# A decoder layer on eight cores: first loads joined or halved, fewer matmuls ahead of the first transposes, and half of a reciprocal given to GpSimd

## The chip, the cores and the metric

The kernel runs on the 8 cores of one Trainium2 chip, one batch element per core, with no exchange between them. The metric is the device time of the slowest core in microseconds (us). A profiled execution also gives, for each core, its span: the time from its first instruction to its last.

## What is computed

One layer for x of shape 128 x 256 per core, in three stages that each add to x:

```python
x = x + attn(layernorm(x), codes * scales, ...) + bo   # 16 heads of 128; q, k, v, o weights
                                                       # = 4-bit codes times a scale per 32 rows
x = x + wkv(time_decay, time_first, layernorm(x), ctx)
x = x + ffn(layernorm(x), ...)                         # 1 shared expert and 7 routed, top 3
```

The second stage is a recurrence over the 128 positions, channel by channel (256 channels), with k the normalised x and v the context:

```python
y_t = (e1 * aa + e2 * v_t) / (e1 * bb + e2)            # aa, bb: decayed sums of e^k v and e^k
```

The kernel makes the two decayed sums with a scan each, adds the own term (`den` and `num`), and multiplies `num` by 1/`den`.

## The kernel before

Weights arrive in 28 loads of 128 x 1024 float32 (512 KB), into 14 stage buffers `w_st`, all issued by SyncE (SP) on one queue. The first 16 are attention weights, in the order Q, K, V of head group 0, Q and K of group 1, V of group 1, O of group 0 and so on; the last 12 are the experts'. A stage buffer is reused once its reader is done.

Attention weights are codes. TensorE spreads a row of scales over 32 rows by a matmul with a 0/1 matrix `spread` (`spread_scales`, L702), and VectorE multiplies the codes by it in two halves of 512 columns (`scale`, L484). The scales lie in two tables, `sc_raw[0]` for loads 0 to 7 and `sc_raw[1]` for loads 8 to 15. ScalarE rounds each table to the matmul's format (L386, L397) and the other engines make the rest that the rounding left (`low_scales` L475 on VectorE, L328 on GpSimd).

V and expert weights are further split in a high part (ScalarE, `high_part` L356) and a low part (GpSimd, `low_part` L288), since v and the experts are made by three fast matmuls each (L679), the last of them with the low part. Q and K projections (`project_T`, L715) take the scaled weights whole.

Every engine runs a list written by hand. At the start:

- SP issues table 0, x, load 0, the constants `cst`, loads 1 and 2, table 1, loads 3 and 4, `row` (a bias row, broadcast), then the rest.
- VectorE: `spread`'s first columns, statistics of x (L457), low scales (L475), the rest of the layernorm (L460, L462, then `lnx` L466), then `scale` of Q, K, V.
- TensorE: `WARM_START` = 8 matmuls of the identity that are thrown away (L770), the two spreads of load 0 (L702), `WARM_X1` = 10 more thrown away (L776), the transposes of `lnx` (L686), the spreads of K and V, the Q projection.
- ScalarE: the cast of table 0, copies of the transposed x, the high part of V 0, the cast of table 1 (L397), then the exponentials of head group 0 (`softmax_exp(0)`, L367).
- GpSimd: constants, rstd (L283, a power of -0.5), `spread`'s other columns, the low part of V 0, x + `row` (L324), low scales of table 1 (L328), then low parts.

A float32 matmul of 128 x 128 shows as two pieces in the profile, so 10 of them are x20.

In the recurrence VectorE runs: scan of e^k (L576), `den` for both channel halves in PSUM (L579), scan of e^k v (L581), reciprocal of half 0 (L584), `num` (L587), y of half 0 (L593), reciprocal of half 1 (L591), y of half 1. TensorE takes each half of y (L844) as it comes. GpSimd at that time runs past_e * ctx and own_e * ctx (L339, L341), low parts 5 and 6 of the experts, and then the power for the third layernorm's rstd (L283), of which VectorE makes `half_r` (L601) ahead of the gate's logits `lg` (L615).

Of the kernel before, what the change touches and what calls it, by code (L numbers as in the profile page):

```python
# [11 lines left out]
P = 128  # L12
# [19 lines left out]
TABLE = FFN // 2  # L32

HS = 3
STAGE = 14
# [18 lines left out]

WARM_START, WARM_X1, WARM_X2, WARM_KEYS = 8, 10, 8, 13
EPS = 1e-5
# [29 lines left out]

def decoder_layer(nc, x_in, ctx_in, weights, scales, consts, rows, out):
    with ExitStack() as stack:
# [10 lines left out]
        def tiles(t):  # L99
            return t.rearrange("p (k c) -> p k c", k=KT)  # L100

        x = sb("x", [P, D])
        ctxT = sb("ctxT", [P, KT, S])
        cst = sb("cst", [P, C_ALL])
        row = sb("row", [P, R_ALL])
        ident = sb("ident", [P, P])
        spread = sb("spread", [P, P // 2, BLK], F32R)
        sc_raw = [sb(f"sc_raw{i}", [P, HALF]) for i in range(2)]
        sc = [sb(f"sc{i}", [P, HALF], F32R) for i in range(2)]
# [58 lines left out]

        x_ld, ctx_ld, cst_ld, row_ld = (sem(n) for n in ("x_ld", "ctx_ld", "cst_ld", "row_ld"))
        sc_ld = [sem(f"sc_ld{i}") for i in range(2)]  # L170
        w_ld = [sem(f"w_ld{i}") for i in range(STAGE)]
# [19 lines left out]
            "x_kept", "keys_psum", "past_s", "own_s", "past_v", "own_v"))  # L191
        sum_e, sum_ev, num_s, den_s, rec_s, y_s, y_psum = (sem(n) for n in (
            "sum_e", "sum_ev", "num_s", "den_s", "rec_s", "y_s", "y_psum"))

# [13 lines left out]
        def stage(i):  # L208

            return w_st[i % STAGE]  # L210

        def loaded(eng, i):
            eng.wait_ge(w_ld[i % STAGE], 16 * (i // STAGE + 1))

# [38 lines left out]
        @block.sync  # L253
        def _(sp):
            sp.dma_start(sc_raw[0][:], scales[0]).then_inc(sc_ld[0], 16)
            sp.dma_start(x[:], x_in).then_inc(x_ld, 16)
            for i in range(FFN + NFFN):

                last = i - STAGE
                if last >= 0:  # L260
                    g, m = LOADS[last]
                    sp.wait_ge(*{Q: (q_psum, g + 1), K: (k_psum, g + 1), V: (w_lo, g + 1 + (g == NG - 1) * LOW_V3),
                                 O: (wo_psum, g + 1)}[m])
                sp.dma_start(stage(i)[:], weights[i]).then_inc(w_ld[i % STAGE], 16)
                if i == 0:
                    sp.dma_start(cst[:], consts).then_inc(cst_ld, 16)
                elif i == 2:
                    sp.dma_start(sc_raw[1][:], scales[1]).then_inc(sc_ld[1], 16)
                elif i == 4:
                    sp.dma_start(row[:], rows.broadcast_to([P, R_ALL])).then_inc(row_ld, 16)  # L270
                elif i == load_of(2, V):
                    sp.dma_start(ctxT[:], ctx_in).then_inc(ctx_ld, 16)
            sp.wait_ge(out_s, 1)
            sp.dma_start(out, x[:]).then_inc(stored, 16)
            sp.wait_ge(stored, 16)


        @block.gpsimd
        def _(pool):
            def rstd_of(k):  # L280

                pool.wait_ge(ln_ve, k + 1)
# [24 lines left out]
            pool.tensor_tensor(spread[:, SPREAD_0:], spread_over(ident[:, SPREAD_0:P // 2], BLK),
                               spread_over(ident[:, P // 2 + SPREAD_0:], BLK), ALU.add).then_inc(spread_rest, 1)
# [12 lines left out]

            low_part(0)
            pool.wait_ge(row_ld, 16)
            pool.tensor_tensor(x[:], x[:], row[:, R_BO:R_BO + D], ALU.add).then_inc(x_bo, 1)  # L324
            u = slice(P // 2, P)
            pool.wait_ge(sc_hi, 2)
            pool.wait_ge(x_bo, 1)
            pool.tensor_tensor(sc[1][u], sc_raw[1][u], sc[1][u].bitcast(F32), ALU.subtract).then_inc(sc_lo1, 1)  # L328
            pool.wait_ge(sc_lo1, 1)
            low_part(1)  # L330
            low_part(2)
            low_parts(0, LOW_V3)
# [15 lines left out]
        def _(act):  # L348
# [35 lines left out]
            act.activation(warm[:], mhalf[:], ACT.Exp)  # L384
            act.wait_ge(sc_ld[0], 16)
            act.copy(sc[0][:], sc_raw[0][:]).then_inc(sc_hi, 1)  # L386
# [8 lines left out]
            high_part(0)  # L395
            act.wait_ge(sc_ld[1], 16)
            act.copy(sc[1][:], sc_raw[1][:]).then_inc(sc_hi, 1)  # L397
# [54 lines left out]
        def _(dve):  # L452
# [24 lines left out]
            def scale(g, m):  # L477

                c = load_of(g, m)
                loaded(dve, c)  # L480
                for k in range(2):
                    dve.wait_ge(bc_psum, 2 * c + k + 1)
                    half = stage(c)[:, k * HALF:(k + 1) * HALF]
# [36 lines left out]
            def outputs(n):  # L520
# [10 lines left out]
                              spread_over(ident[:, P // 2:P // 2 + SPREAD_0], BLK), add).then_inc(spread_first, 1)  # L531
            dve.wait_ge(x_ld, 16)
            layernorm(0, x[:], lambda: None, low_scales)
            scale(0, Q)
# [31 lines left out]
            def centred():  # L566
# [11 lines left out]
            dve.wait_ge(own_s, 1)  # L578
            dve.tensor_tensor(den_ps, before(sum_e_ps), own_e[:], add).then_inc(den_s, 1)  # L579
            dve.wait_ge(past_v, 1)  # L580
            dve.tensor_tensor_scan(flat(sum_ev_ps), flat(decay_ps), flat(past_ev), 0.0, mult,  # L581
                                   add).then_inc(sum_ev, 1)
            dve.wait_ge(den_s, 1)
            dve.reciprocal(dinv[:, 0], den_ps[:, 0]).then_inc(rec_s, 1)  # L584
# [4 lines left out]
            for ct in range(KT):  # L589
                if ct:  # L590
                    dve.reciprocal(dinv[:, ct], den_ps[:, ct]).then_inc(rec_s, 1)  # L591
                dve.wait_ge(rec_s, ct + 1)
                dve.tensor_tensor(y[:, ct], num_ps[:, ct], dinv[:, ct], mult).then_inc(y_s, 1)  # L593
# [353 lines left out]
```

## Time and profile before

| | us |
|---|---|
| time, median of 3 runs | 90.6 (90.5 to 90.88) |
| time of the profiled execution | 91.0 |
| span of its slowest core (7) | 88.9 |
| spans of the other cores | 87.1, 87.3, 88.7, 87.1, 87.5, 87.0, 88.5 (cores 0 to 6) |
| busy: TensorE matmul, VectorE, ScalarE, GpSimd | 81.4, 57.4, 38.7, 47.9 |

2.1 us of the profiled execution lie around the span. TensorE is busy for 92% of it, so the time is lost and won by what TensorE's list waits for, and by matmuls in that list that nobody needs. The eight cores do the same work and differ only in what reaches them and when.

### The profile page before, as it was taken

The numbers are of one execution on the slowest core, as the hardware profiler recorded it, in microseconds if no ns is written. First come the engines' busy times: TensorE is split into PE (matmuls) and PEld (weight loads), VectorE is DVE, ScalarE is ACT, GpSimd is POOL, SyncE is SP. The second block draws the span as 40 slices with busy tenths as digits, with TensorE's granted clock in tenths as the row PEclk, the third lists the DMA queues.
The fourth block names the chain that finished last, engine by engine and source line by source line (L and its number), as shares of the span: only waits on it lengthen the run. The fifth ranks groups of instructions, "written<-read, shape, count | busy, mean of one in ns | idle before, by whom it ended". The sixth has DMA issues, their size and how long they took to land.

```text
span 88.9 us, 1453 instructions; the slowest of 8 cores (87.0 to 88.9 us)
## 1 busy us (share of the span) xinstructions
PE 81.4 (92%) x495; PEld 71.5 (80%) x495; DVE 57.4 (64%) x126; ACT 38.7 (44%) x91; POOL 47.9 (54%) x42
## 2 busy tenths in 40 slices
PE   2969999999889999999999989999879999999980
PEld 2959999889769899899999849868568677988970
DVE  2167049868969958498782963347946899537540
ACT  6020041526342706138978649619612833532500
POOL 4007930693072002800799999527997999980000
PEclk9999999999999999999999999999999999999999
DMA  1879899999999999999961797610000000000001
GB/s 19 231 191 262 261 322 368 288 343 320 347 326 348 348 306 335 322 308 310 295 212 48 179 245 217 269 44 0 0 0 0 0 0 0 0 0 0 0 7 59
DMA packets 5046, 15.85 MB, mean 178 GB/s; under 512 B 688, under 2 KB 1200, under 8 KB 5040
## 3 DMA queue, kind: packets, MB, share of 16 engines
q1 hardware_dynamic: 5040, 15.77, 57.1%
q8 instruction: 4, 0.07, 0.4%
q14 instruction: 2, 0.02, 0.1%
HBM read 15.64 MB, written 0.13 MB: 177 GB/s over the span
## 4 chain that ended last, share of the span: by engine, by line
PE 68%; DVE 18%; issue 4%; DMA 4%; ACT 1%; POOL 1%; DVEq 0%; ACTq 0%
PE q_ps L715 8%; PE bc_ps L702 7%; PE w_ps L758 7%; PE w_ps L679 6%; PE k_ps L715 6%; PE v_ps L679 5%; PE w_ps L776 4%; DMA sc_raw<-scales 4%; DVE w_st L484 4%; PE t_ps L748 4%; PE s_ps L732 4%; PE q_ps L679 3%; PE bc_ps L679 3%; PE k_ps L679 2%; DVE h L647 1%
## 5 line engine op out<-in xcount | busy, mean ns | idle before, releaser
L484 DVE TENSOR_TENSOR w_st<-w_st,bc_ps 128x512 f32<-128x512 f32 x26 | 16.6, 681 | 2.0 <-PE bc_ps L702 1.8
L702 PE MATMUL bc_ps<-sc,spread 128*128 128x512 f32 x26 | 9.8, 459 | 1.5 <-DVE w_st L484 0.8
L288 POOL TENSOR_TENSOR w_s2l<-w_st,w_s2h 128x1024 fp32r<-128x1024 f32 x2 | 4.8, 2380 | 7.8 <-ACT w_s2h L356 7.8
L367 ACT ACTIVATE s_ps<-s_ps,nmx 128x128 f32<-128x128 f32 x14 | 4.8, 339 | 9.4 <-DVE nmx L502 8.5
L715 PEld LDWEIGHTS q_ps<-xnf,w_st 128*128 128x128 f32 x64 | 7.8, 192 | 0.3
L758 PE MATMUL w_ps<-w_st,oT 128*128 128x256 f32 x32 | 7.9, 379 | 0.0
L715 PEld LDWEIGHTS k_ps<-xnf,w_st 128*128 128x128 f32 x64 | 7.7, 192 | 0.3
L715 PE MATMUL q_ps<-xnf,w_st 128*128 128x128 f32 x64 | 7.8, 275 | 0.0
L715 PE MATMUL k_ps<-xnf,w_st 128*128 128x128 f32 x64 | 7.8, 275 | 0.0
L288 POOL TENSOR_TENSOR w_s1l<-w_st,w_s1h 128x1024 fp32r<-128x1024 f32 x2 | 4.8, 2381 | 4.2 <-ACT w_s1h L356 4.2
L288 POOL TENSOR_TENSOR w_s0l<-w_st,w_s0h 128x1024 fp32r<-128x1024 f32 x2 | 4.8, 2397 | 3.3 <-ACT w_s0h L356 3.3
L758 PEld LDWEIGHTS w_ps<-w_st,oT 128*128 128x128 f32 x32 | 5.7, 190 | 0.6
L702 PEld LDWEIGHTS bc_ps<-sc,spread 128*128 128x128 f32 x26 | 4.2, 200 | 2.2 <-issue 2.2
L766 PE MATMUL bc_ps<-sc,spread 128*128 128x512 f32 x21 | 5.4, 405 | 0.0
L770 PE MATMUL bc_ps<-ident 128*128 128x128 f32 x16 | 3.8, 431 | 1.7 <-POOL ident L298 1.7
L283 POOL TENSOR_TENSOR rstd<-veps,mhalf 128x1 f32<-128x1 f32 x3 | 1.7, 557 | 6.6 <-DVE veps L462 6.6
L288 POOL TENSOR_TENSOR w_s4l<-w_st,w_s4h 128x1024 fp32r<-128x1024 f32 x1 | 2.4, 2387 | 5.3 <-ACT w_s4h L356 5.3
L770 PEld LDWEIGHTS bc_ps<-ident 128*128 128x128 f32 x16 | 3.5, 331 | 1.7 <-POOL ident L298 1.7
L288 POOL TENSOR_TENSOR w_s3l<-w_st,w_s3h 128x1024 fp32r<-128x1024 f32 x2 | 4.8, 2397 | 0.0
L766 PEld LDWEIGHTS bc_ps<-sc,spread 128*128 128x128 f32 x21 | 3.9, 188 | 0.8
L776 PEld LDWEIGHTS w_ps<-ident 128*128 128x128 f32 x20 | 4.3, 318 | 0.2
L776 PE MATMUL w_ps<-ident 128*128 128x128 f32 x20 | 4.1, 399 | 0.0
(261 smaller groups left out, 203.2 us busy)
## 6 DMA issues: line engine op xcount, KB each, us to landing
w_st<-weights SPq DMA_DIRECT2D x28, 512.0 KB, 13.1
sc_raw<-scales SPq DMA_DIRECT2D x2, 256.0 KB, 7.4
row<-rows SPq DMA_DIRECT2D x1, 135.0 KB, 11.8
x<-x_in SPq DMA_DIRECT2D x1, 128.0 KB, 3.6
ctxT<-ctx_in SPq DMA_DIRECT2D x1, 128.0 KB, 15.9
out<-x SPq DMA_DIRECT2D x1, 128.0 KB, 1.7
cst<-consts SPq DMA_DIRECT2D x1, 33.0 KB, 6.8
```

Of the source, the lines that this page charges most:

```text
L288: pool.tensor_tensor(lo[:], whole(i)[:], hi[:].bitcast(F32), ALU.subtract).then_inc(w_lo, 1)
L367: a = act.activation(at, at, ACT.Exp, bias=nmx[:, i:i + 1], accum_out=rsum[:, i:i + 1])
L484: dve.tensor_tensor(half, half, spread_banks(c)[k][:], mult).then_inc(row_mul, 1)
L679: mm = pe.matmul(out_, l[a], r[b], start=start and n == i == 0, stop=stop and n == len(passes) - 1 and i == len(pairs) - 1)
L702: pe.matmul(spread_banks(c)[k][:], lhs, sc[c // TABLE][:], start=True, stop=True).then_inc(bc_psum, 1)
L715: mm = pe.matmul(ps[:, i * S:(i + 1) * S], w[:, at:at + DH], xnf[:, kt], start=kt == 0, stop=kt == KT - 1)
L732: mm = pe.matmul(scores_at(g, i), qT[:, i], kT[:, i], start=True, stop=True)
L748: mm = pe.matmul(o[:, i - some.start], v_sb[g % 2][:, i], pT[:, i], start=True, stop=True)
L758: mm = pe.matmul(w_ps[:, 0:D], oT[g % 2][:, i], w[:, at[i]:at[i] + D], start=False, stop=g == NG - 1 and i == GH - 1)
L766: pe.matmul(bc_ps[1][:], lhs, sc[0][:], start=True, stop=True)
L770: pe.matmul(bc_ps[1][:, 0:P], ident[:], ident[:], start=True, stop=True)
L776: pe.matmul(w_ps[:, 0:P], ident[:], ident[:], start=True, stop=True)
```

## The change

1. SP: x and table 0 come as one load `first` (128 x 768). Loads 0 and 1 come as two halves of 512 columns each, with a semaphore per half, which `scale` waits for half by half. `cst` follows behind load 1. Table 1 is joined with `row` (now stored for all 128 partitions) as `second` (128 x 782) and issued behind load 4, where `row` was alone; table 1 was behind load 2.
2. `WARM_START` goes from 8 to 11, `WARM_X1` from 10 to 2.
3. In the first layernorm the low scales are made behind the statistics (as `meanwhile`), not between them.
4. `den` is made in two halves: half 1 goes to SBUF (`y[:, 1]`), half 0 to PSUM as before. GpSimd raises half 1 to the power of -1, behind `own_ev`; VectorE's second reciprocal is gone.

```diff
-WARM_START, WARM_X1, WARM_X2, WARM_KEYS = 8, 10, 8, 13
+WARM_START, WARM_X1, WARM_X2, WARM_KEYS = 11, 2, 8, 13
...
-            sp.dma_start(sc_raw[0][:], scales[0]).then_inc(sc_ld[0], 16)
-            sp.dma_start(x[:], x_in).then_inc(x_ld, 16)
-            for i in range(FFN + NFFN):
+            sp.dma_start(first[:], first_in).then_inc(first_ld, 16)
+            for i in range(HALVED):
+                for k in range(2):
+                    at = slice(k * HALF, (k + 1) * HALF)
+                    sp.dma_start(stage(i)[:, at], weights[i][:, at]).then_inc(half_ld[i][k], 16)
+            sp.dma_start(cst[:], consts).then_inc(cst_ld, 16)
+            for i in range(HALVED, FFN + NFFN):
...
+                if i == load_of(1, K):
+                    sp.dma_start(second[:], second_in).then_inc(second_ld, 16)
...
             low_part(0)
-            pool.wait_ge(row_ld, 16)
+            pool.wait_ge(second_ld, 16)
...
+            pool.wait_ge(den_s, 1)
+            pool.tensor_tensor(dinv[:, 1], y[:, 1], mone[:].broadcast_to([P, S]), ALU.pow).then_inc(rec_p, 1)
             low_parts(LOW_X2, LOW_Y)
             rstd_of(2)
...
             high_part(0)
-            act.wait_ge(sc_ld[1], 16)
+            act.wait_ge(second_ld, 16)
             act.copy(sc[1][:], sc_raw[1][:]).then_inc(sc_hi, 1)
...
                 for k in range(2):
+                    if c < HALVED:
+                        dve.wait_ge(half_ld[c][k], 16)
                     dve.wait_ge(bc_psum, 2 * c + k + 1)
...
-            layernorm(0, x[:], lambda: None, low_scales)
+            layernorm(0, x[:], low_scales)
...
-            dve.tensor_tensor(den_ps, before(sum_e_ps), own_e[:], add).then_inc(den_s, 1)
+            dve.tensor_tensor(y[:, 1], sum_e_ps[:, 1, 0:S], own_e[:, 1], add).then_inc(den_s, 1)
+            dve.tensor_tensor(den_ps[:, 0], sum_e_ps[:, 0, 0:S], own_e[:, 0], add).then_inc(den_s, 1)
...
             for ct in range(KT):
-                if ct:
-                    dve.reciprocal(dinv[:, ct], den_ps[:, ct]).then_inc(rec_s, 1)
-                dve.wait_ge(rec_s, ct + 1)
+                dve.wait_ge((rec_s, rec_p)[ct], 1)
                 dve.tensor_tensor(y[:, ct], num_ps[:, ct], dinv[:, ct], mult).then_inc(y_s, 1)
```

SP's list at the start, before and now (`w_st` are the weight loads):

```order
L255 DMA sc_raw<-scales 128x512
L256 DMA x<-x_in 128x256
L264 DMA w_st<-weights 128x1024
L266 DMA cst<-consts 128x66
L264 DMA w_st<-weights 128x1024 x2
L268 DMA sc_raw<-scales 128x512
L264 DMA w_st<-weights 128x1024 x2
L270 DMA row<-rows 128x270
L264 DMA w_st<-weights 128x1024 x5
```

```order
L260 DMA first<-first_in 128x768
L264 DMA w_st<-weights 128x512 x4
L265 DMA cst<-consts 128x66
L273 DMA w_st<-weights 128x1024 x3
L275 DMA second<-second_in 128x782
L273 DMA w_st<-weights 128x1024 x5
```

Table 1 moved from behind the third weight load to behind the fifth. GpSimd's list from the context products on, before and now:

```order
L339 TENSOR_TENSOR past_ev<-past_e,ctxT 128x2x128
L341 TENSOR_TENSOR own_ev<-own_e,ctxT 128x256
L288 TENSOR_TENSOR w_s9l<-w_st,w_s9h 128x1024
L288 TENSOR_TENSOR w_s10l<-w_st,w_s10h 128x1024
L283 TENSOR_TENSOR rstd<-veps,mhalf 128x1
```

```order
L345 TENSOR_TENSOR past_ev<-past_e,ctxT 128x2x128
L347 TENSOR_TENSOR own_ev<-own_e,ctxT 128x256
L350 TENSOR_TENSOR dinv<-y,mone 128x128
L293 TENSOR_TENSOR w_s9l<-w_st,w_s9h 128x1024
L293 TENSOR_TENSOR w_s10l<-w_st,w_s10h 128x1024
L288 TENSOR_TENSOR rstd<-veps,mhalf 128x1
```

The new power stands ahead of two low parts and of the power that makes rstd. VectorE's list from the first scan to the third layernorm, before and now:

```order
L576 SCALAR_TENSOR_TENSOR v_ps<-q_ps,past_e 128x258
L579 TENSOR_TENSOR bc_ps<-v_ps,own_e 128x256
L581 SCALAR_TENSOR_TENSOR t_ps<-q_ps,past_ev 128x258
L584 RECIPROCAL dinv<-bc_ps 128x128
L587 TENSOR_TENSOR bc_ps<-t_ps,own_ev 128x256
L593 TENSOR_TENSOR y<-bc_ps,dinv 128x128
L591 RECIPROCAL dinv<-bc_ps 128x128
L593 TENSOR_TENSOR y<-bc_ps,dinv 128x128
L457 BN_STATS st<-s_ps 128x6
```

```order
L588 SCALAR_TENSOR_TENSOR v_ps<-q_ps,past_e 128x258
L592 TENSOR_TENSOR y<-v_ps,own_e 128x128
L593 TENSOR_TENSOR bc_ps<-v_ps,own_e 128x128
L595 SCALAR_TENSOR_TENSOR t_ps<-q_ps,past_ev 128x258
L598 RECIPROCAL dinv<-bc_ps 128x128
L601 TENSOR_TENSOR bc_ps<-t_ps,own_ev 128x256
L605 TENSOR_TENSOR y<-bc_ps,dinv 128x128 x2
L466 BN_STATS st<-s_ps 128x6
```

The two products y now stand next to each other, with no reciprocal between them.

## Rows read from the trace of the kernel before

**Rows 1.** Cores: span in us, mean granted TensorE clock (1 is full).
```profile
core 7: 88.9 us, clock 1.000
```

**Rows 2.** Chain of waits of core 7: start us, us, what.
```profile
6.19 1.19 PE bc_ps L702 x2
7.38 3.94 PE w_ps L776 x20
11.31 0.22 PE k_ps L686 x2
...
12.46 1.79 PE q_ps L715 x16
```

**Rows 3.** Chain of waits of core 1, the same warming.
```profile
7.10 2.40 PE w_ps L776 x20
```

**Rows 4.** Timeline of core 7: start us, us, engine, line, operation, out<-in, idle before.
```profile
1.69 3.79 PE L770 MATMUL bc_ps<-ident 128*128 128x128 f32 x16 [1.69 <-POOL ident L298]
...
7.11 0.41 DVE L466 TENSOR_SCALAR lnx<-x,mv,rstd 128x256 f32<-128x256 f32 x1 [0.67 <-POOL rstd L283]
...
13.84 0.69 DVE L484 TENSOR_TENSOR w_st<-w_st,v_ps 128x512 f32<-128x512 f32 x1
...
16.11 0.62 ACT L397 CAST sc<-sc_raw 128x512 fp32r<-128x512 f32 x1
...
18.74 0.30 PEld L679 LDWEIGHTS v_ps<-w_s0l,xnTh 128*128 128x128 f32 x2 [0.17 <-POOL w_s0l L288]
...
19.52 0.34 ACT L367 ACTIVATE s_ps<-s_ps,nmx 128x128 f32<-128x128 f32 x1 [2.80 <-DVE nmx L502]
...
21.88 0.68 DVE L490 SCALAR_TENSOR_TENSOR qT<-q_ps,bq 128x512 f32<-128x512 f32 x1
```

**Rows 5.** Core 7: issue of load 2 on SP's queue (timeline).
```profile
3.10 0.43 SPq L264 DMA_DIRECT2D w_st<-weights  x1
```

**Rows 6.** Core 7: DMA issues of that moment; the last number is us to landing.
```profile
w_st<-weights SPq DMA_DIRECT2D x1, 512.0 KB, 10.7
```

**Rows 7.** Chain of waits of core 0: load 1, from issue to landing.
```profile
2.63 8.00 DMA w_st<-weights
```

**Rows 8.** Timeline of core 4: GpSimd waits for `row`, VectorE for load 5.
```profile
18.78 0.73 POOL L324 TENSOR_TENSOR x<-x,row 128x256 f32<-128x256 f32 x1 [1.98 <-DMA row<-rows]
...
21.11 1.28 DVE L484 TENSOR_TENSOR w_st<-w_st,bc_ps 128x512 f32<-128x512 f32 x2 [0.35 <-DMA w_st<-weights]
```

**Rows 9.** Timeline of core 0: first exponential, last addition.
```profile
17.54 0.34 ACT L367 ACTIVATE s_ps<-s_ps,nmx 128x128 f32<-128x128 f32 x1 [2.71 <-DVE nmx L502]
...
84.37 0.42 DVE L661 TENSOR_TENSOR x<-w_ps,x 128x256 f32<-128x256 f32 x1 [1.20 <-PE w_ps L679]
```

**Rows 10.** Timeline of core 7: last addition.
```profile
86.36 0.42 DVE L661 TENSOR_TENSOR x<-w_ps,x 128x256 f32<-128x256 f32 x1 [1.20 <-PE w_ps L679]
```

**Rows 11.** Timeline of core 7, recurrence to gate.
```profile
61.16 0.74 POOL L341 TENSOR_TENSOR own_ev<-own_e,ctxT 128x256 f32<-128x256 f32 x1
...
61.87 2.39 POOL L288 TENSOR_TENSOR w_s9l<-w_st,w_s9h 128x1024 fp32r<-128x1024 f32 x1
...
63.69 0.95 DVE L591 RECIPROCAL dinv<-bc_ps 128x128 f32<-128x128 f32 x1
...
64.22 2.34 POOL L288 TENSOR_TENSOR w_s10l<-w_st,w_s10h 128x1024 fp32r<-128x1024 f32 x1
64.67 0.29 DVE L593 TENSOR_TENSOR y<-bc_ps,dinv 128x128 f32<-128x128 f32 x1
...
67.32 0.55 POOL L283 TENSOR_TENSOR rstd<-veps,mhalf 128x1 f32<-128x1 f32 x1 [0.76 <-DVE veps L462]
...
67.73 0.51 PE L856 MATMUL t_ps<-cst,pT 128*128 128x7 f32 x4
67.84 2.40 POOL L288 TENSOR_TENSOR w_s11l<-w_st,w_s11h 128x1024 fp32r<-128x1024 f32 x1
...
68.28 0.22 DVE L615 SCALAR_TENSOR_TENSOR lg<-t_ps,rstd,row 128x7 f32<-128x7 f32 x1
```

More of the change, by code:

```diff
@@ L32 @@
 TABLE = FFN // 2
+HALVED = 2
 HS = 3
@@ L84, in down_load, with decoder_layer @@
     return DOWN_AT[e // 2]
-def decoder_layer(nc, x_in, ctx_in, weights, scales, consts, rows, out):
+def decoder_layer(nc, first_in, consts, second_in, ctx_in, weights, out):
     with ExitStack() as stack:
@@ L100, in tiles @@
             return t.rearrange("p (k c) -> p k c", k=KT)
-        x = sb("x", [P, D])
+        first = sb("first", [P, D + HALF])
+        second = sb("second", [P, HALF + R_ALL])
+        cst = sb("cst", [P, C_ALL])
+        x, sc_raw = first[:, 0:D], [first[:, D:], second[:, 0:HALF]]
+        row = second[:, HALF:]
         ctxT = sb("ctxT", [P, KT, S])
-        cst = sb("cst", [P, C_ALL])
-        row = sb("row", [P, R_ALL])
         ident = sb("ident", [P, P])
         spread = sb("spread", [P, P // 2, BLK], F32R)
-        sc_raw = [sb(f"sc_raw{i}", [P, HALF]) for i in range(2)]
         sc = [sb(f"sc{i}", [P, HALF], F32R) for i in range(2)]
@@ L115, in decoder_layer @@
         mhalf, veps = sb("mhalf", [P, 1]), sb("veps", [P, 1])
+        mone = sb("mone", [P, 1])
         warm = sb("warm", [P, 1])
@@ L166, in decoder_layer @@
         up_ps, hT_ps, lg_ps = [q_ps, k_ps, *bc_ps], [t_ps, s_ps, v_ps], t_ps
-        x_ld, ctx_ld, cst_ld, row_ld = (sem(n) for n in ("x_ld", "ctx_ld", "cst_ld", "row_ld"))
-        sc_ld = [sem(f"sc_ld{i}") for i in range(2)]
+        first_ld, cst_ld, second_ld, ctx_ld = (sem(n) for n in ("first_ld", "cst_ld", "second_ld", "ctx_ld"))
+        half_ld = [[sem(f"half_ld{i}{k}") for k in range(2)] for i in range(HALVED)]
         w_ld = [sem(f"w_ld{i}") for i in range(STAGE)]
@@ L191, in decoder_layer @@
             "x_kept", "keys_psum", "past_s", "own_s", "past_v", "own_v"))
-        sum_e, sum_ev, num_s, den_s, rec_s, y_s, y_psum = (sem(n) for n in (
-            "sum_e", "sum_ev", "num_s", "den_s", "rec_s", "y_s", "y_psum"))
+        sum_e, sum_ev, num_s, den_s, rec_s, rec_p, y_s, y_psum = (sem(n) for n in (
+            "sum_e", "sum_ev", "num_s", "den_s", "rec_s", "rec_p", "y_s", "y_psum"))
         centre_s, x2c_s, half_s = (sem(n) for n in ("centre_s", "x2c_s", "half_s"))
@@ L212, in loaded @@
         def loaded(eng, i):
-            eng.wait_ge(w_ld[i % STAGE], 16 * (i // STAGE + 1))
+            eng.wait_ge(w_ld[i % STAGE], 16 * (i // STAGE + (i % STAGE >= HALVED)))
         def parts_of(i):
@@ L264, in _ @@
                 sp.dma_start(stage(i)[:], weights[i]).then_inc(w_ld[i % STAGE], 16)
[L265 to L270, printed above, removed]
+                if i == load_of(1, K):
+                    sp.dma_start(second[:], second_in).then_inc(second_ld, 16)
                 elif i == load_of(2, V):
@@ L295, in _ @@
             pool.memset(mhalf[:], -0.5).then_inc(pool_cst, 1)
+            pool.memset(mone[:], -1.0)
             pool.memset(tri[:], 1.0).then_inc(pool_cst, 1)
@@ L384, in _ @@
             act.activation(warm[:], mhalf[:], ACT.Exp)
-            act.wait_ge(sc_ld[0], 16)
+            act.wait_ge(first_ld, 16)
             act.copy(sc[0][:], sc_raw[0][:]).then_inc(sc_hi, 1)
@@ L479, in scale @@
                 c = load_of(g, m)
-                loaded(dve, c)
+                if c >= HALVED:
+                    loaded(dve, c)
                 for k in range(2):
+                    if c < HALVED:
+                        dve.wait_ge(half_ld[c][k], 16)
                     dve.wait_ge(bc_psum, 2 * c + k + 1)
@@ L531, in _ @@
                               spread_over(ident[:, P // 2:P // 2 + SPREAD_0], BLK), add).then_inc(spread_first, 1)
-            dve.wait_ge(x_ld, 16)
-            layernorm(0, x[:], lambda: None, low_scales)
+            dve.wait_ge(first_ld, 16)
+            layernorm(0, x[:], low_scales)
             scale(0, Q)
@@ L582, in _ @@
                                    add).then_inc(sum_ev, 1)
-            dve.wait_ge(den_s, 1)
+            dve.wait_ge(den_s, 2)
             dve.reciprocal(dinv[:, 0], den_ps[:, 0]).then_inc(rec_s, 1)
@@ L928 @@
     cols += [a["L0_ffn_gate_w"].reshape(KT, P, NE).transpose(1, 0, 2).reshape(P, KT * NE)]
+    scales = np.concatenate([scales, scales], 1)
+    rows = np.concatenate([a["L0_attn_bo"], a["L0_ffn_gate_b"], a["L0_ffn_biases"]])
     shared = {
+        "consts": np.concatenate(cols, 1),
+        "second_in": np.concatenate([scales[1], np.tile(rows, (P, 1))], 1),
         "weights": np.concatenate([att, ffn]),
-        "scales": np.concatenate([scales, scales], 1),
-        "consts": np.concatenate(cols, 1),
-        "rows": np.concatenate([a["L0_attn_bo"], a["L0_ffn_gate_b"], a["L0_ffn_biases"]])[None],
     }
     shared = {k: np.ascontiguousarray(v) for k, v in shared.items()}
-    arrays = [{"x_in": np.ascontiguousarray(a["x"][b]),
+    arrays = [{"first_in": np.concatenate([a["x"][b], scales[0]], 1),
                "ctx_in": np.ascontiguousarray(a["ctx_2048"][b].reshape(S, KT, P).transpose(2, 1, 0)),
@@ L943 @@
     out = nc.dram_tensor("out", (S, D), mb.dt.from_np(a["x"].dtype), kind="ExternalOutput").ap()
-    decoder_layer(nc, t["x_in"], t["ctx_in"], t["weights"], t["scales"], t["consts"], t["rows"], out)
+    decoder_layer(nc, t["first_in"], t["consts"], t["second_in"], t["ctx_in"], t["weights"], out)
     r = run_bass_kernel_spmd(nc, arrays, core_ids=list(range(NB)))
```

## The prediction

> **What bounds the kernel now.** I read the cores first, then the chain of waits of the slowest, then the timeline at its start, and last the landings. The slowest core spans 88.9 us at a mean granted clock of 1.000 [rows 1], and its last addition starts at 86.36 [rows 10]. The profiled execution took 91.0, so 4.64 us lie behind (and around) that addition. The three timed runs have a median of 90.6, which is 0.4 less than the profiled one; I sum against 91.0 and take 0.4 off at the end.
>
> At the start, the chain of core 7 is TensorE's own list: two spreads, then 3.94 us of discarded matmuls, the transposes at 11.31 and the Q projection at 12.46 [rows 2]. The layernorm's output had been ready since 7.11 + 0.41 = 7.52 [rows 4]. So 3.8 us of discarded work stand in the way. On core 1 the same 20 pieces took 2.40 us [rows 3]. The Q projection's 16 pieces of the same shape take 1.79 us, 0.112 each [rows 2]; the first warming needs 3.79 for 16, over 0.2 each [rows 4]. So although the granted clock reads full, TensorE starts at half of its 2.4 GHz and comes to full speed at a moment that differs from core to core: late on core 7, early on core 1. That moment spreads the cores.
>
> Is the rest rigid? From the first exponential to the last addition it is 86.36 - 19.52 = 66.84 us on core 7 [rows 4, 10] and 84.37 - 17.54 = 66.83 on core 0 [rows 9]. Whatever moves the start moves the end by as much.
>
> **The discarded matmuls.** Three more (6 pieces at about 0.21) lengthen the first batch to about 6.5, when the two spreads can start anyway: VectorE's low scales now come behind the statistics, so they end near 6.4 instead of 6.05, and `lnx` ends near 6.85, as the 0.7 of low scales no longer stand ahead of the statistics but beside GpSimd's power. The spreads then take until 7.4 at half speed. Two discarded matmuls instead of ten take 4 pieces, 0.85 at half speed, 0.45 at full. The transposes go at 7.5 to 8.3 instead of 11.3, the Q projection at 9 to 9.6 instead of 12.46. **On TensorE's list this is a gain of about 2.9 us on core 7**, and the 0.7 us pause that the first batch left before the spreads is closed.
>
> **What is late next.** Three things come by DMA and don't move with it.
> - Load 1 (K) lands at 2.63 + 8.00 = 10.63 on core 0 [rows 7]. Halves let the first half be scaled while the second lands, which saves one half's 0.6 there at most.
> - Load 2 (V): 3.10 + 10.7 = 13.8 on core 7 [rows 5, 6], exactly when its V weights are scaled, 13.84 [rows 4]. The change puts as many bytes ahead of it as before. From there the low part of V reaches TensorE at 18.74 with 0.17 of idle [rows 4], so this path hardly moves on core 7. Only the scores, which wait for K, come about 0.55 earlier there, and qT at 21.88 with them. This bound gives a last addition at 86.36 - 0.55 = 85.8.
> - Table 1 now rides in `second`, which ends at the same byte of the queue as `row` did. On core 4 GpSimd had to wait for `row` until 18.78 [rows 8]; cores 3 and 6 show 18.74. Before, ScalarE cast table 1 at 16.11 [rows 4]. **Behind this wait in ScalarE's list stand the exponentials of group 0**, and behind them VectorE's probabilities and qT. So the first exponential can't start before 18.75 + 0.62 less an overlap of 0.07 = 19.3, against 19.52 on core 7 and 17.54 on core 0 before. Last addition: 19.3 + 66.84 = 86.1. It may be better, as `second` has whole rows and no broadcast, or worse, as it is 391 KB in one load; by the spread of the landings I give it 1 us down and 0.3 up.
>
> Load 5 holds VectorE at 21.11 on core 4 [rows 8], whose span of 87.5 is 1.4 less than core 7's; so 86.36 - 1.4 = 85.0 is the floor of all this. Front: 86.1 - 86.36 = **-0.2**, bounds -1.4 and +0.3. The wish of 2.9 us shrinks to that because the late core's transposes stood only just ahead of its DMAs. GpSimd's wait for `second` (x + `row`, low scales of table 1) ends where it ended before: zero.
>
> **The recurrence.** VectorE drops a reciprocal (0.95) between its two products y, and issues one more addition, 0.2. Half 1 of y could be ready at about 63.9 instead of 64.67; TensorE's matmuls for half 0 fill the time to 64.35, so the transposed x could come 0.7 earlier. But the gate's logits at 68.28 need two things, TensorE's product (67.73 + 0.51) and the rstd that GpSimd starts at 67.32, with only 0.76 of idle ahead of it [rows 11]. GpSimd is busy from 61.16 with `own_ev` and two low parts until 66.56; the new power stands ahead of both low parts. With d for its cost, start to start, rstd can't start before 66.56 + d. **The tail moves by d - 0.76**, and at best by -0.67.
>
> What is d? The trace has a power of one column only: from 67.32 to the next start at 67.84, 0.52. Plain work: 256 columns from 61.16 to 61.87, 0.71; 1024 columns from 61.87 to 64.22, 2.35 [rows 11]. That is 2.1 ns a column and 0.16 fixed. Lower end: 0.52 + 127 x 0.0021 = 0.79. Upper end: if the 0.36 that a power costs beyond the fixed part recur in each column, 128 x 0.36 = 46 us. I take 1.0, twice the plain price per column over the 0.52, since all other rows of this engine are a fixed piece and a small slope. **Tail: 1.0 - 0.76 = +0.25.** Even the lower end gives no gain. The low parts behind it have over 5 us until TensorE uses them.
>
> The GPSIMD Engine Reference of the Trainium skill (section 3.1) gives about 12 cycles per element for loops that branch on data; taken for a power, that would put d near 1.8, an estimate from that page. No row here shows it, and the price of rival 2 is worked out without it.
>
> **Sum:** 91.0 - 0.2 + 0.25 = 91.05, less the 0.4 between the profiled execution and the median: 90.65, **90.7**.
>
> **Rivals.**
> 1. *The DMAs are early and the front gain shows.* Loads 2 and `second` land on all cores as on the better ones (core 0's `row` wait was none). The floor is then load 5: 85.0. That is 91.0 - 1.4 + 0.25 - 0.4 = 89.5; halfway, 89.9. For it: landings scatter by 2 us from core to core, and one execution is all I saw. Against: the slowest of eight cores counts, and three had `row` at 18.74 or later.
> 2. *The power is dear (slower).* It stands ahead of GpSimd's two low parts and rstd, and costs the whole time d - 0.76. From d = 1.25 the kernel is slower by over 0.5%. At five times the plain slope d is 0.52 + 127 x 0.0105 = 1.85, tail +1.1, time 91.5; at 2.5 us, 92.2. For it: one column of power takes over twice what a plain one does. Against: nothing in the trace but the form of the other rows.
> 3. *The change doesn't do what it says:* TensorE doesn't reach full speed sooner, since it idles more once the ten matmuls are gone. The Q and K projections at half speed would take 3.6 each instead of 1.8, from 9.6 to 16.8, against 12.46 + 1.79 + 1.79 = 16.04 before; the front is then 0.8 later, time 91.6. TensorE: Matmul & The Clock Gate of the Trainium skill (Part 1) says that the clock is set by how busy the array has lately been, which speaks for this rival; the rows show only that cores 1 and 7 differ, not what an idle stretch costs.
>
> **Chances.** Forecast (90.3 to 91.0) 0.38; rival 1, 0.27; rival 2, 0.30; rival 3, 0.05. The range from 89.8 to 92.2 leaves out the far ends of rivals 1 and 2. About 0.5% (0.45 us) is what a measurement can tell here: faster 0.29, within it 0.38, slower 0.33.
>
> **What would show it.** The transposes at 7.5 to 8.3 on all cores and the cores' ends drawn together; ScalarE idle ahead of the cast of table 1 with the DMA named as releaser, and the first exponential right behind it; VectorE's second y at about 63.9 in core 7's count; no idle on GpSimd ahead of the last rstd. It would be wrong if the first exponential still waits for VectorE's maximum on every core, if the slowest core's Q projection is later than 10, or if rstd again has idle ahead of it.

## The result, and the profile after

The changed kernel takes 116.0 us (median of six runs, 108.68 to 116.41); the kernel before took 90.7 beside it (six runs, 89.74 to 91.11). In four of the six, cores of one die or both were granted less of TensorE's clock than the others, down to 0.78, as can happen to any kernel on eight cores, so the ratio **1.203 [1.191, 1.215]** (in brackets its 95% interval), like every ratio and median of an experiment below, is taken over undisturbed executions alone (108.7 and 109.1 for the changed kernel). The forecast was 90.7, range 89.8 to 92.2. It is slower by 20%, far outside.

In the profiled execution cores 4 to 7 had a granted clock of 0.78 to 0.79 and cores 0 to 3 one of 0.90 to 0.92, so I read core 2.

```profile
core 2: 106.2 us, clock 0.904
...
core 7: 114.4 us, clock 0.779
```

Where the time went stands in the costliest groups of the changed kernel's page, which is that of its slowest core, 7 (busy us, mean ns, idle before and its releaser):

```profile
L350 POOL TENSOR_TENSOR dinv<-y,mone 128x128 f32<-128x128 f32 x1 | 20.7, 20743 | 0.0
...
L856 PE MATMUL w_ps<-y,centre 128*128 128x128 f32 x8 | 1.9, 384 | 18.3 <-DVE y L605 18.3
...
L605 DVE TENSOR_TENSOR y<-bc_ps,dinv 128x128 f32<-128x128 f32 x2 | 0.6, 292 | 18.8 <-POOL dinv L350 18.8
```

One GpSimd instruction, the power, is busy for 20.7 us; VectorE waits 18.8 us for it ahead of the second `y`, and TensorE 18.3 us for VectorE. The timeline of core 2 on GpSimd, which answers to [rows 11]:

```profile
58.62 0.74 POOL L347 TENSOR_TENSOR own_ev<-own_e,ctxT 128x256 f32<-128x256 f32 x1
59.31 20.75 POOL L350 TENSOR_TENSOR dinv<-y,mone 128x128 f32<-128x128 f32 x1
80.02 2.35 POOL L293 TENSOR_TENSOR w_s9l<-w_st,w_s9h 128x1024 fp32r<-128x1024 f32 x1
82.33 2.38 POOL L293 TENSOR_TENSOR w_s10l<-w_st,w_s10h 128x1024 fp32r<-128x1024 f32 x1
84.67 0.55 POOL L288 TENSOR_TENSOR rstd<-veps,mhalf 128x1 f32<-128x1 f32 x1
```

From start to start the power takes 80.02 - 59.31 = 20.71 us. The two low parts and `rstd` follow without idle; the 0.76 of idle that stood ahead of `rstd` is gone. On VectorE and TensorE of core 2:

```profile
60.99 0.29 DVE L605 TENSOR_TENSOR y<-bc_ps,dinv 128x128 f32<-128x128 f32 x1
...
80.09 0.29 DVE L605 TENSOR_TENSOR y<-bc_ps,dinv 128x128 f32<-128x128 f32 x1 [18.81 <-POOL dinv L350]
...
80.44 1.22 PE L856 MATMUL w_ps<-y,centre 128*128 128x128 f32 x4 [18.39 <-DVE y L605]
...
85.52 0.21 DVE L627 SCALAR_TENSOR_TENSOR lg<-t_ps,rstd,second 128x7 f32<-128x7 f32 x1
...
103.63 0.43 DVE L673 TENSOR_TENSOR first<-w_ps,first 128x256 f32<-128x256 f32 x1 [1.20 <-PE w_ps L691]
```

The logits `lg` start at 85.52, 0.85 after `rstd` does. At the front, ScalarE of core 2:

```profile
16.08 0.62 ACT L406 CAST sc<-second 128x512 fp32r<-128x512 f32 x1 [2.06 <-DMA second<-second_in]
16.93 0.34 ACT L376 ACTIVATE s_ps<-s_ps,nmx 128x128 f32<-128x128 f32 x1 [0.23 <-DVE nmx L514]
```

The first exponential starts at 16.93 here, and at 17.63 on the latest core; it was 19.52 on the late core 7 and 17.54 on core 0 [rows 4, 9]. From first exponential to last addition it is 103.63 - 16.93 = 86.70, against the 66.84 of before: **19.86 us more** (19.9 to 20.2 on cores 0, 1 and 3). All of the loss is behind the first exponential, and the front is better than it was.

### The profile page after: what moved, and what is told of

It reads as the page before. It is cut to its first block, busy times and chain, and to the rows that moved or that the text cites. A ratio compares the mean times of both kernels' runs of the same rounds, so it can differ in the third digit from the quotient of the medians.

```text
span 114.3 us, 1437 instructions; the slowest of 8 cores (106.2 to 114.4 us)
## 1 busy us (share of the span) xinstructions
PE 89.6 (78%) x485; PEld 78.8 (69%) x485; DVE 56.6 (49%) x126; ACT 38.9 (34%) x91; POOL 68.9 (60%) x44
## 4 chain that ended last, share of the span: by engine, by line
PE 63%; POOL 26%; DVE 5%; issue 2%; ACT 1%; POOLq 0%; ACTq 0%; DVEq 0%
POOL dinv L350 18%; PE q_ps L727 7%; PE k_ps L727 7%; PE w_ps L770 7%; PE bc_ps L714 6%; PE w_ps L691 6%; PE v_ps L691 5%; PE bc_ps L691 4%; PE bc_ps L782 4%; PE t_ps L760 3%; PE s_ps L744 2%; POOL w_s0l L293 2%; POOL w_s10l L293 2%; POOL w_s9l L293 2%; PE bc_ps L778 2%
## 5 line engine op out<-in xcount | busy, mean ns | idle before, releaser
L350 POOL TENSOR_TENSOR dinv<-y,mone 128x128 f32<-128x128 f32 x1 | 20.7, 20743 | 0.0
L856 PE MATMUL w_ps<-y,centre 128*128 128x128 f32 x8 | 1.9, 384 | 18.3 <-DVE y L605 18.3
L856 PEld LDWEIGHTS w_ps<-y,centre 128*128 128x128 f32 x8 | 1.6, 270 | 18.6 <-DVE y L605 18.6
L714 PE MATMUL bc_ps<-sc,spread 128*128 128x512 f32 x26 | 10.3, 480 | 0.6 <-DVE w_st L496 0.5
L605 DVE TENSOR_TENSOR y<-bc_ps,dinv 128x128 f32<-128x128 f32 x2 | 0.6, 292 | 18.8 <-POOL dinv L350 18.8
L770 PE MATMUL w_ps<-w_st,oT 128*128 128x256 f32 x32 | 9.5, 437 | 0.0
L727 PEld LDWEIGHTS q_ps<-xnf,w_st 128*128 128x128 f32 x64 | 8.8, 215 | 0.7 <-issue 0.5
L727 PEld LDWEIGHTS k_ps<-xnf,w_st 128*128 128x128 f32 x64 | 8.8, 215 | 0.3
L727 PE MATMUL q_ps<-xnf,w_st 128*128 128x128 f32 x64 | 8.9, 300 | 0.0
L727 PE MATMUL k_ps<-xnf,w_st 128*128 128x128 f32 x64 | 8.9, 299 | 0.0
L778 PE MATMUL bc_ps<-sc,spread 128*128 128x512 f32 x21 | 6.2, 449 | 0.0
L714 PEld LDWEIGHTS bc_ps<-sc,spread 128*128 128x128 f32 x26 | 4.6, 217 | 1.1 <-issue 1.0
## 6 DMA issues: line engine op xcount, KB each, us to landing
w_st<-weights SPq DMA_DIRECT2D x26, 512.0 KB, 13.7
```

The costliest lines, as they stand in the source:

```text
L350: pool.tensor_tensor(dinv[:, 1], y[:, 1], mone[:].broadcast_to([P, S]), ALU.pow).then_inc(rec_p, 1)
L714: pe.matmul(spread_banks(c)[k][:], lhs, sc[c // TABLE][:], start=True, stop=True).then_inc(bc_psum, 1)
L727: mm = pe.matmul(ps[:, i * S:(i + 1) * S], w[:, at:at + DH], xnf[:, kt], start=kt == 0, stop=kt == KT - 1)
L770: mm = pe.matmul(w_ps[:, 0:D], oT[g % 2][:, i], w[:, at[i]:at[i] + D], start=False, stop=g == NG - 1 and i == GH - 1)
L778: pe.matmul(bc_ps[1][:], lhs, sc[0][:], start=True, stop=True)
L856: mm = pe.matmul(x3T_ps[:, kt * P:(kt + 1) * P], centre[:, kt != ct], y[:, ct], start=False, stop=ct == KT - 1, skip_group_check=True)
```

## The experiments

Two theories for the loss. **A:** the instruction itself is dear in each column, and the end moves by its cost d less 0.76. **B:** the loss comes from where it stands: another engine beside it, a wait, or TensorE's clock after the idle stretch. For the front the question was how much the joined loads and the shorter warming bring, and whether the wait for `second` costs what the prediction said. Ratios below are against the kernel before, timed on the same chip.

**1. The power part alone, on the kernel before.**

```
             pool.wait_ge(den_s, 1)
+            pool.tensor_tensor(dinv[:, 1], y[:, 1], mone[:].broadcast_to([P, S]), ALU.pow).then_inc(rec_p, 1)
...
-                if ct:
-                    dve.reciprocal(dinv[:, ct], den_ps[:, ct]).then_inc(rec_s, 1)
-                dve.wait_ge(rec_s, ct + 1)
+                dve.wait_ge((rec_s, rec_p)[ct], 1)
```

> The kernel before with the power alone (denominators in two halves, half 1 raised to -1 on GpSimd). Theory A (the power costs 20.7 us start to start whatever runs before it, and GpSimd has 0.76 us of idle ahead of rstd): 90.7 + 20.7 - 0.76 = 110.6 us, in an execution where no die is slowed further. Theory B (the 20.7 depend on what else was changed, such as SBUF addresses): clearly off that.

Measured, in its one execution: 109.97. On GpSimd of its slowest core (timeline of core 6):

```profile
61.15 20.74 POOL L346 TENSOR_TENSOR dinv<-y,mone 128x128 f32<-128x128 f32 x1
81.86 2.35 POOL L289 TENSOR_TENSOR w_s9l<-w_st,w_s9h 128x1024 fp32r<-128x1024 f32 x1
```

81.86 - 61.15 = 20.71 again, with the front of before. From first exponential to last addition the three cores on which load 5 landed by 19.6 take 86.65 to 86.76, which is 19.8 to 19.9 over 66.84. On the other five load 5 landed at 20.0 to 21.7, and they take 87.6 to 88.9; the longest, core 3, also has VectorE idle for 2.5 us until load 4 lands. So the loss comes whole with the power, and late loads stand on top of it.

**2. The same instruction in the same place, as a multiplication.** The computation is another one, the waits are the same.

```
-            pool.tensor_tensor(dinv[:, 1], y[:, 1], mone[:].broadcast_to([P, S]), ALU.pow).then_inc(rec_p, 1)
+            pool.tensor_tensor(dinv[:, 1], y[:, 1], mone[:].broadcast_to([P, S]), ALU.mult).then_inc(rec_p, 1)
```

> The changed kernel with the power's operation alone replaced by a multiplication, same place, same operands, so the outputs of the recurrence's half 1 are not the reference's. Theory A (the operation alone is dear, the place costs d - 0.76): d is 0.43 us, the tail moves by -0.33, so 0.3 us under e1_front: 88.5 us, and rstd follows the low part on GpSimd without idle. Theory B (the place is what hurts, through the wait and the split addition): over e1_front.

Measured: 88.68 (four executions, 88.24 to 89.17), ratio 0.981 [0.970, 0.993]. GpSimd and VectorE of core 0:

```profile
60.20 0.40 POOL L350 TENSOR_TENSOR dinv<-y,mone 128x128 f32<-128x128 f32 x1
60.55 2.39 POOL L293 TENSOR_TENSOR w_s9l<-w_st,w_s9h 128x1024 fp32r<-128x1024 f32 x1
...
65.22 0.56 POOL L288 TENSOR_TENSOR rstd<-veps,mhalf 128x1 f32<-128x1 f32 x1
```

```profile
61.87 0.49 DVE L605 TENSOR_TENSOR y<-bc_ps,dinv 128x128 f32<-128x128 f32 x2
...
64.74 0.15 DVE L471 TENSOR_SCALAR veps<-mv 128x1 f32<-128x1 f32 x1
```

With d = 0.35 both products `y` go back to back and nothing waits for GpSimd's result. From first exponential to last addition the cores take 66.31 to 66.45, that is 0.39 to 0.53 less than 66.84; d - 0.76 gives -0.41. It can't be much better, as `rstd` follows the two low parts at 65.22, though VectorE's `veps` had been there from 64.89. So the wait, the place and the extra addition cost nothing that shows: B falls for all but the clock.

**3. A quarter of the columns by the power, the rest by VectorE.**

```
+            pool.tensor_tensor(dinv[:, 1, 0:POWS], y[:, 1, 0:POWS], mone[:].broadcast_to([P, POWS]), ALU.pow).then_inc(rec_p, 1)
...
+                    dve.reciprocal(dinv[:, 1, POWS:S], y[:, 1, POWS:S]).then_inc(rec_s, 1)
```

> The changed kernel with 32 of the 128 columns of half 1 raised on GpSimd and the other 96 by VectorE's reciprocal. Theory A (each column costs 0.159 us, from (20.7 - 0.52)/127): the power takes 0.52 + 31 x 0.159 = 5.5 us, the tail moves by 4.7, time e1_front + 4.7, about 93.5. Theory B (a fixed cost of the first wide power, such as code that is loaded): still near 20 us, time about 108.

Measured, in its one execution: 94.02. GpSimd and VectorE of its slowest core, 3:

```profile
60.45 5.44 POOL L351 TENSOR_TENSOR dinv<-y,mone 128x32 f32<-128x32 f32 x1
65.85 2.35 POOL L294 TENSOR_TENSOR w_s9l<-w_st,w_s9h 128x1024 fp32r<-128x1024 f32 x1
```

```profile
62.34 0.74 DVE L606 RECIPROCAL dinv<-y 128x96 f32<-128x96 f32 x1
...
65.99 0.29 DVE L609 TENSOR_TENSOR y<-bc_ps,dinv 128x128 f32<-128x128 f32 x1 [2.91 <-POOL dinv L351]
```

From start to start 5.40 for 32 columns. With 20.71 for 128 that is (20.71 - 5.40) / 96 = **0.16 us per column**, and 5.40 - 32 x 0.16 = 0.3 fixed. One column by this gives 0.46; the row of before had 0.52. Three widths lie close to one line, which settles A. (Whether the cost also depends on the exponent or the values wasn't tried.) On core 3 the first exponential was at 18.09 and the last addition at 89.46: 71.37, which is 4.53 over 66.84; d - 0.76 = 4.64.

**And the clock?** Windows of core 2 of the changed kernel, across the power (stretch and its length; busy us and count of PE, PEld, DVE, ACT, POOL; granted clock; DMA share; GB/s):

```profile
62.00:66.00 4.00, 0.05 (x1) 0.00 (x0) 0.00 (x0) 0.00 (x0) 4.00 (x1) 0.72 0.00 0
70.00:74.00 4.00, 0.00 (x0) 0.00 (x0) 0.00 (x0) 0.00 (x0) 4.00 (x1) 0.50 0.00 0
78.00:82.00 4.00, 1.56 (x7) 1.57 (x8) 0.29 (x1) 0.31 (x1) 4.00 (x2) 0.50 0.00 0
82.00:86.00 4.00, 4.00 (x18) 3.34 (x17) 1.90 (x9) 0.48 (x3) 4.00 (x4) 0.72 0.00 0
86.00:90.00 4.00, 3.43 (x16) 2.52 (x15) 3.27 (x14) 2.83 (x7) 4.00 (x3) 1.00 0.00 0
```

In the idle stretch the granted clock goes down to 0.50, the lower of the two levels (1.2 GHz), and in the window from 86 it is back at 2.4 GHz. Yet the stretch from first exponential to last addition is 19.86 longer where d - 0.76 alone gives 19.95. TensorE's slow work stood beside GpSimd's low parts and was covered by them on this core. On core 1 it wasn't quite: the logits waited for TensorE.

```profile
85.62 0.23 DVE L627 SCALAR_TENSOR_TENSOR lg<-t_ps,rstd,second 128x7 f32<-128x7 f32 x1 [0.20 <-PE t_ps L868]
```

There it is 20.22 longer. So the clock costs at most about 0.3 of some 20 us, and what is left of B is that.

**4. The front alone:** the changed kernel with VectorE doing both reciprocals as before, and nothing on GpSimd.

```
-            pool.wait_ge(den_s, 1)
-            pool.tensor_tensor(dinv[:, 1], y[:, 1], mone[:].broadcast_to([P, S]), ALU.pow).then_inc(rec_p, 1)
...
-                dve.wait_ge((rec_s, rec_p)[ct], 1)
+                if ct:
+                    dve.reciprocal(dinv[:, ct], den_ps[:, ct]).then_inc(rec_s, 1)
+                dve.wait_ge(rec_s, ct + 1)
```

> The changed kernel with the power taken out: both denominators in one addition and two reciprocals on VectorE, as before. Everything ahead of the recurrence stays changed. Theory A (the front gained because the loads landed early and alike on all cores): in the changed kernel's profile the latest first exponential was at 17.6 us against 19.5 before, the rest is rigid, so this should take 90.7 - 1.9 = 88.8 us. Theory B (the prediction's: table 1 lands at up to 18.7 and holds the exponentials, the early landings of that one profile were luck): 90.5.

Measured: 90.71 in the profiled execution and 89.32 in another, too few for a ratio. In the profiled one a single core set the time. ScalarE and the last addition on core 5:

```profile
18.67 0.62 ACT L403 CAST sc<-second 128x512 fp32r<-128x512 f32 x1 [4.89 <-DMA second<-second_in]
19.20 0.34 ACT L373 ACTIVATE s_ps<-s_ps,nmx 128x128 f32<-128x128 f32 x1
...
86.09 0.42 DVE L670 TENSOR_TENSOR first<-w_ps,first 128x256 f32<-128x256 f32 x1 [1.20 <-PE w_ps L688]
```

This is the forecast of the front within 0.1 us (18.75, 19.3, 86.1), but on one core of eight. The other seven have their first exponential by 17.9 and spans of 86.3 to 87.3 against 88.7. The same kernel again, with more executions:

> e1_front once more, with more rounds, since only one of its executions was undisturbed. Theory A (front gain from an earlier first exponential, held on some executions by `second`): 89.3 to 89.6, between e9_cast (89.2) and before (89.7 to 90.6 here), with the slowest core the one where `second` lands last. Theory B (the front alone is worth nothing): within 0.3 of before.

89.55 (three executions, 89.52 to 90.08), ratio **0.990 [0.982, 0.998]**. The front is worth about 1%, between the two theories. The slowest core of this profile is 3, and there it isn't `second` that holds the exponential:

```profile
17.43 0.62 ACT L403 CAST sc<-second 128x512 fp32r<-128x512 f32 x1 [1.73 <-DMA second<-second_in]
18.59 0.35 ACT L373 ACTIVATE s_ps<-s_ps,nmx 128x128 f32<-128x128 f32 x1 [0.55 <-DVE nmx L511]
```

It waits for VectorE's maximum, and VectorE had stood idle for 2.37 us until load 2 (V) landed at 13.3 on this core, against 11.2 to 12.6 on the others.

**5. Is it the wait for `second`?** The front alone, with ScalarE's cast of table 1 put behind the exponentials of group 0:

```
-            act.wait_ge(second_ld, 16)
-            act.copy(sc[1][:], sc_raw[1][:]).then_inc(sc_hi, 1)
             for g in range(NG):
...
+                if g == 0:
+                    act.wait_ge(second_ld, 16)
+                    act.copy(sc[1][:], sc_raw[1][:]).then_inc(sc_hi, 1)
```

> e1_front with ScalarE's cast of table 1 moved behind the exponentials and the copy of V of head group 0, so that nothing urgent stands behind the wait for `second`. Theory A (in e1_front the slowest core is the one where `second` lands last and holds the first exponential; it was 19.2 us with `second` at 18.7 on core 5): the slowest core's first exponential comes at 17.5 or earlier, its last addition at 84.4 to 85.0, time 88.7 to 89.2, and the runs scatter less than e1_front's. Theory B (the wait is not what sets the slowest core): as e1_front, 89.3 to 90.7.

89.2 (88.70 to 89.42), ratio 0.991 [0.986, 0.995]. ScalarE of core 3, whose first exponential is the latest of the eight: it waits for VectorE's maximum and for nothing else.

```profile
17.18 0.34 ACT L373 ACTIVATE s_ps<-s_ps,nmx 128x128 f32<-128x128 f32 x1 [2.90 <-DVE nmx L512]
...
19.03 0.66 ACT L412 CAST sc<-second 128x512 fp32r<-128x512 f32 x1
```

The same was tried on the front alone by issuing `second` behind load 2, two loads earlier in the queue, and then with V's load halved too:

```
-                if i == load_of(1, K):
+                if i == load_of(0, V):
                     sp.dma_start(second[:], second_in).then_inc(second_ld, 16)
```

> e1_front with `second` issued behind load 2 instead of behind load 4. Theory A: `second` lands 3 us earlier, by 15.5, and never holds the exponentials; loads 3 and 4 land 1.2 us later, which their scalings still allow; as e9_cast, 88.7 to 89.4. Theory B (loads 3 and 4 then hold the scores of group 1): slower than e1_front, over 90.

88.92 (88.45 to 89.36), ratio 0.990 [0.985, 0.995].

```
-HALVED = 2
+HALVED = 3
```

> The best front so far (`second` behind load 2, as in e8_second2) with load 2 halved too, so that V's first half is scaled while the second lands. Theory A (V's scaling starts at load 2's landing on every core, 11.3 to 11.9): its end comes 0.5 earlier, TensorE's K projection then becomes the bound of the scores, so 0.2 to 0.5 under e8_second2: 88.5. Theory B (K and the spreads already bind): as e8_second2, 88.9.

89.1 (88.63 to 89.51), ratio **0.984 [0.977, 0.990]**; the expectation of 88.5 was a little too good. `second` is there by 13.7 at the latest in this profile, and the cores are drawn together: 86.0 to 86.6. Of the versions that compute the whole layer this has the lowest ratio to the kernel before. The three intervals overlap each other and that of the front alone (0.982 to 0.998), so what the late `second` costs on average isn't resolved.

**6. Which half of the front pays?** The shorter warming alone, on the kernel before:

```
-WARM_START, WARM_X1, WARM_X2, WARM_KEYS = 8, 10, 8, 13
+WARM_START, WARM_X1, WARM_X2, WARM_KEYS = 11, 2, 8, 13
```

> The kernel before with the discarded matmuls alone changed (11 and 2 instead of 8 and 10). Theory A (the late cores' TensorE list was the bound in front, the DMAs come next): transposes at 7.5 to 8.5 on every core, table 1 early as before, time set by load 2's or load 5's landing, 89.4. Theory B (the DMAs already were the bound): 90.6, no change.

89.66, ratio 0.998 [0.994, 1.002]: nothing that can be told from no change. The transposes did move, to 7.0 to 7.9 on all eight cores. But in the profile load 5, which landed at 22.1, holds VectorE on core 6:

```profile
22.15 1.29 DVE L484 TENSOR_TENSOR w_st<-w_st,bc_ps 128x512 f32<-128x512 f32 x2 [1.13 <-DMA w_st<-weights]
```

From first exponential to last addition this core takes 68.07, not 66.84, and it is the slowest.

The loads alone, with the old warming and low scales:

```
-WARM_START, WARM_X1, WARM_X2, WARM_KEYS = 11, 2, 8, 13
+WARM_START, WARM_X1, WARM_X2, WARM_KEYS = 8, 10, 8, 13
...
-            layernorm(0, x[:], low_scales)
+            layernorm(0, x[:], lambda: None, low_scales)
```

> e1_front with the old discarded matmuls (8 and 10) and the old place of the low scales: the loads alone are changed. Theory A: the late cores' transposes are again at about 11, the first exponential at 19 or later there, time as before, 90.6. Theory B (the joined and halved loads brought the gain through earlier landings): 89.3.

89.34 (89.14 to 89.48), ratio 0.995 [0.992, 0.998]. In that profile the transposes stood at 8.35 to 9.1 on all cores, so the late core of the first profile (11.31, [rows 2]) was absent here, whether by the new loads or by chance one profile can't tell. The loads bring 0.5% by themselves.

**7. Which of the loads?** The front alone, with `second` taken apart again: table 1 by itself, then `row` as 128 reads of one row.

```
-                    sp.dma_start(second[:], second_in).then_inc(second_ld, 16)
+                    sp.dma_start(second[:, 0:HALF], second_in).then_inc(second_ld, 16)
+                    sp.dma_start(second[:, HALF:], rows_in.broadcast_to([P, R_ALL])).then_inc(row_ld, 16)
```

> e1_front with `second` taken apart behind load 4: table 1 as one load, then `row` as the old broadcast of one row to all partitions. Theory A (the broadcast, 128 reads of the same 1 KB, held up the queue before): load 5 again lands at up to 20 to 22 us on some cores (18.1 to 19.9 with whole rows, 21.1 and 22.1 before) and the time is 0.3 to 0.8 over e1_front. Theory B (the first loads made the landings even): load 5 stays under 19, time as e1_front; table 1 lands 1 us earlier than `second`.

89.86 (89.21 to 89.95), ratio 0.990 [0.981, 0.998]. And the other way round, `second` in one piece but the first loads apart and whole as before:

```
-HALVED = 2
+HALVED = 0
...
-            sp.dma_start(first[:], first_in).then_inc(first_ld, 16)
+            sp.dma_start(first[:, D:], first_in[:, D:]).then_inc(first_ld, 16)
+            sp.dma_start(first[:, 0:D], first_in[:, 0:D]).then_inc(x_ld, 16)
```

> The new warming and list, but the old first loads (table 0 and x apart, loads 0 and 1 whole, cst behind load 0); only table 1 and `row` are joined behind load 4. Theory A (the broadcast was what held the queue): loads 0 to 2 land as before (load 2 at up to 12.5 to 13.8), load 5 under 19. Theory B (the first loads made the landings even): load 1 near 10.7 and load 2 up to 13 again, load 5 up to 21; time 0.5 over e1_front in both, since load 2 leads to V's low part.

90.1 (89.51 to 90.6), ratio 0.993 [0.987, 0.999]. The times don't part the two, so no time here shows what the broadcast costs; the landings do. Load 5 on core 3 in the two traces, its issue on SP's queue and its own entry in the DMA view (KB, us from issue to landing). With the broadcast:

```profile
6.96 0.64 SPq L273 DMA_DIRECT2D w_st<-weights  x1
...
w_st<-weights SPq DMA_DIRECT2D x1, 512.0 KB, 14.2
```

and with whole rows in one load:

```profile
6.52 0.67 SPq L269 DMA_DIRECT2D w_st<-weights  x1
...
w_st<-weights SPq DMA_DIRECT2D x1, 512.0 KB, 12.4
```

That is 21.2 against 18.9; the front alone, with the first loads of this first trace, has 19.9 and 19.1 on its latest core. On the latest core, load 5 lands at 21.1 to 22.1 in the four profiles that have the broadcast (before, the warming alone, the power alone, this one) and at 18.1 to 19.9 in the ten that don't. The number of loads in front doesn't explain it, as it is ten ahead of load 5 both in the kernel before and in the changed one; a `row` loaded apart but as whole rows wasn't tried. Halving and joining do a smaller thing: load 1 is there on the latest core by 9.8 to 10.5 in the ten profiles that have it in halves, and by 10.8 to 11.0 in the four that have it whole.

## Why the prediction was wrong

**The step that failed is the size of d**, the power's cost from start to start. I took 1.0; it is 20.71. The upper bound of 46 stood in the working, with the reasoning that the 0.36 which one column costs beyond the fixed part may recur in each, and so it nearly does: 0.16 of it recurs and 0.2 doesn't. I then dropped that end, because the other rows of GpSimd are "a fixed piece and a small slope". But those rows are sums and copies, and none of them says anything about a power. The only row with a power had one column, and a row of one column can't tell fixed from recurring cost. Rival 2 had the mechanism and the condition right (the whole of d - 0.76, slower from 1.25 on), but its price stopped at 92.2 for no reason that a row gave. With the bound kept open, as the range was meant to hold the bounds of unknown costs, it would have reached to 91.0 + 46 - 0.76 - 0.4, over 135. The sentence on the GPSIMD Engine Reference of the Trainium skill (section 3.1) came nearer than my own value, but taken for a power the trace doesn't agree with it: the estimate of 1.8 is under a tenth of the 20.71.

**The law of the tail held.** d - 0.76 was asked at three sizes: -0.41 against -0.39 to -0.53 measured (multiplication), 4.64 against 4.53 (32 columns), 19.95 against 19.86 to 20.22 (128, cores 0 to 3). No idle was left ahead of the last `rstd`, as foretold. VectorE's second `y` could have stood at 63.9 - 19.52 = 44.4 behind the first exponential; with the multiplication it is about 44.2. That a free power would bring no more than the slack of `rstd` was right too.

**The front was undersold.** I had -0.2 and it is about -0.9 (1% of 90.7), between that and the bound of -1.4. The transposes at 7.0 to 8.0 on all cores were foretold (7.5 to 8.3). The mechanism, that `second` holds the exponentials, was right where `second` is late: it set the 90.71. In the changed kernel's own trace it mostly isn't. The first exponential stands right behind the cast on core 3 alone; on the other seven it waits another 0.07 to 1.06 us for VectorE's maximum. Wrong was the landing that I took for granted: `second` is there at 15.8 to 16.3 in the changed kernel, not at 18.75, which came from a trace with the broadcast in it. With whole rows and the same place in the queue the latest core has it at 16.3 to 17.4 in seven profiles and at 18.65 in one, so the forecast landing can still happen. The floor of 85.0 by load 5 rested on the broadcast too: with V's load halved the last addition stands at 83.5 to 84.0 on all cores. Rival 1 took early DMAs as luck; for load 5 it was the layout of the loads, for `second` some luck stays in it.

**The rest was not as rigid as I took it.** 66.84 was read on two cores. It holds (66.8 to 67.0 in the versions without the power) where VectorE waits for no late load, but is 67.26 on core 4 of the kernel before, and 68.07 on core 6 with the warming alone, where VectorE waits for load 5.

**Rival 3 didn't happen.** The Q and K projections stand at full speed on core 2 of the changed kernel (timeline, TensorE):

```profile
8.22 1.95 PE L727 MATMUL q_ps<-xnf,w_st 128*128 128x128 f32 x16
10.01 1.97 PE L727 MATMUL k_ps<-xnf,w_st 128*128 128x128 f32 x16
```

10.01 - 8.22 = 1.79 from one to the next, the same as in [rows 2], where rival 3 wanted 3.6; on the other cores both projections take 1.8 to 1.9. And the gain of 2.9 us on TensorE's list, which the prediction said would shrink, shrank even more than said: the warming alone brings 0.2% [-0.2, 0.6].

## What to carry to other kernels

An operation that an engine hasn't done at this width has no price until it is measured at this width: a row of one column bounds the fixed part and leaves the slope open, and rows of other operations don't close it. If a cost may recur per column, keep the product in the range, or spend the first experiment on it. Put the wait for a load that is needed late behind the work that is needed now, and take broadcasts of one row out of a queue that others stand behind. (Both made landings or waits better here; neither is resolved in the time.)

## What the runs showed of the hardware

- GpSimd's power in float32 on 128 partitions costs 0.52 us for 1 column, 5.40 for 32 and 20.71 for 128 (start to start), a multiplication of 128 columns 0.35. VectorE's reciprocal of 128 columns took 0.95 [rows 11], so the power of a tile of this size is over 20 times as dear. By the same line the 0.76 of slack ahead of `rstd` would have covered a power of some three columns, an estimate.
- Behind a load that reads one row 128 times (135 KB) the next load landed at 21.1 to 22.1 on the latest core, and at 18.1 to 19.9 where the same bytes came as whole rows in one load with the table.
- While TensorE idled from 62.05 to 80.44 on core 2, the granted clock was 0.72 at 62 to 66 and 0.50 at 70 to 74; work came back at 80.44, and the clock was 0.72 at 82 to 86 and 1.00 at 86 to 90. It cost at most about 0.3 us here, since GpSimd set the pace of that stretch.
